# Matmuls of zeros on TensorE ahead of and between the first transposes of a fused attention and FFN block

### What is the reference?

```python
x = x + attn(layernorm(x))      # qkv = n @ Wqkv + bqkv; causal softmax(q k^T / 8) v; @ Wproj + bproj
x = x + ffn(layernorm(x))       # n @ W^T + b + (n @ V_r) @ C^T
```

### What does the change do?

VectorE zeroes one half of the last p_sb buffer (128 x 512, bf16) after its other constants. TensorE waits for that and for `ones`, runs 26 matmuls of 512 columns with the zeros as moving operand into pv_d (nothing reads what they write), and then starts its list. Behind the transposes of tiles 0 and 1 it runs six more each; the semaphore that releases the copy of the tile is raised by the last transpose, ahead of the six.

```diff
+        s_zero = E(nc.semaphore("s_zero"))
...
+            def turning(count):
+
+                for _ in range(count):
+                    e.matmul(pv_d[0:64, :], ones[:], p_sb[:, P_BUFS - 1, 0, :], start=True, stop=True)
+
+            pe.wait_ge(s_const, 2)
+            pe.wait_ge(s_zero, 1)
+            turning(26)
             for s in steps:
...
                         for c in range(KC):
                             i = e.transpose(bank_bf(n)[:, c * 128:(c + 1) * 128], xn_of(t)[:, c * 128:(c + 1) * 128], id_b[:])
                         i.then_inc(s_u, 1)
+                        if t < 2:
+                            turning(6)
...
             e.memset(ones[:], 1.0).then_inc(s_const, 1)
+            e.memset(p_sb[:, P_BUFS - 1, 0, :], 0.0).then_inc(s_zero, 1)
```

### What does the profiler show before the change?

One profiled execution on the slowest core, in us unless ns is written; L12 is line 12 of the kernel. 1 busy time (PEld: TensorE's weight loads), 2 busy tenths in 40 slices (PEclk: granted clock), 3 DMA queues, 4 the chain that ended last, 5 costly groups with the idle time before them and its releaser, 6 DMA issues.

```text
span 577.2 us, 12563 instructions; the slowest of 8 cores (571.9 to 577.2 us)
## 1 busy us (share of the span) xinstructions
PE 533.3 (92%) x4545; PEld 246.6 (43%) x4545; DVE 259.8 (45%) x409; ACT 344.7 (60%) x482; POOL 178.6 (31%) x207
## 2 busy tenths in 40 slices
PE   1789899899899999999999999999999999999986
PEld 1344444444344444444444443444444444444443
DVE  5420356655455444333333255635444354443562
ACT  2452556665666665667767666767666575665151
POOL 1210355232121201110112143653535535343351
PEclk9989999999999999999999999999999999999999
DMA  8899900111122110100005464222122221111103
GB/s 180 193 170 163 150 1 2 39 37 37 38 56 56 37 38 1 37 2 2 1 2 79 70 139 81 74 74 68 43 74 76 73 76 74 41 72 40 70 2 145
DMA packets 18077, 37.73 MB, mean 65 GB/s; under 512 B 3401, under 2 KB 9569, under 8 KB 18017
## 3 DMA queue, kind: packets, MB, share of 16 engines
q1 hardware_dynamic: 7601, 26.31, 14.3%
q0 software_dynamic: 10416, 10.62, 13.3%
HBM read 39.15 MB, written 8.39 MB: 82 GB/s over the span
## 4 chain that ended last, share of the span: by engine, by line
PE 77%; ACT 6%; issue 6%; DVE 6%; DMA 4%; DVEq 0%; ACTq 0%; POOL 0%; SPq 0%; POOLq 0%
PE fb L594 36%; PE sc L672 12%; PE pv_o L690 9%; PE pv_d L694 8%; PE sc L597 6%; ACT p_sb L838 4%; PE fb L597 3%; DMA wv<-wqkv 2%; DMA k_fm<-x 1%; DVE stats L719 1%; DVE stats L720 1%; DMA x_in<-x 1%; PE fb L655 1%; ACT xn_b L816 1%; PE fb L643 1%
## 5 line engine op out<-in xcount | busy, mean ns | idle before, releaser
L838 ACT ACTIVATE p_sb<-sc 128x1024 bf16<-128x1024 f32 (+1 forms) x320 | 268.1, 891 | 119.9 <-PE sc L672 119.7
L565 POOL TENSOR_TENSOR p_sb<-p_sb,tri_sb 128x256 bf16<-128x256 bf16 x128 | 87.6, 696 | 281.2 <-ACT p_sb L838 280.2
L690 PE MATMUL pv_o<-p_sb,v_sb 128*64 128x512 bf16 (+3 forms) x640 | 111.4, 349 | 2.5 <-POOL p_sb L565 1.6
L694 PE MATMUL pv_d<-p_sb,ones 128*64 128x512 bf16 (+3 forms) x640 | 109.2, 347 | 0.0
L672 PE MATMUL sc<-qa,k_fm 64*128 64x512 bf16 (+3 forms) x640 | 91.6, 349 | 14.5 <-ACT p_sb L838 11.6
L594 PE MATMUL fb<-wv,xnt 128*64 128x512 bf16 x608 | 76.1, 383 | 1.3 <-DVE wq L793 0.9
L583 POOL TENSOR_TENSOR wq<-wq,bfn_bc 128x512 f32<-128x512 f32 x32 | 40.9, 1300 | 75.1 <-DVE xn_b L736 57.2
L594 PE MATMUL fb<-xnt,wk 128*64 128x512 bf16 x496 | 61.8, 383 | 0.9 <-DVE qa L771 0.9
L594 PE MATMUL fb<-xnt,wq 128*64 128x512 bf16 x496 | 60.9, 382 | 0.0
L672 PEld LDWEIGHTS sc<-qa,k_fm 64*128 64x128 bf16 x640 | 24.9, 93 | 77.0 <-issue 71.0
L690 PEld LDWEIGHTS pv_o<-p_sb,v_sb 128*64 128x64 bf16 x640 | 36.9, 110 | 33.8 <-issue 5.4
(11 more groups left out here) (83 smaller groups left out, 449.5 us busy)
## 6 DMA issues: line engine op xcount, KB each, us to landing
x_in<-x SPq DMA_DIRECT2D x22, 512.0 KB, 3.5
y<-wq SPq DMA_DIRECT2D x16, 512.0 KB, 2.6
xnt<-x SPq DMA_DIRECT2D x6, 512.0 KB, 3.7
k_fm<-x SPq DMA_DIRECT2D x4, 512.0 KB, 8.5
wq<-wqkv POOLq DMA_DIRECT2D x2, 1024.0 KB, 24.3
wk<-wqkv POOLq DMA_DIRECT2D x2, 1024.0 KB, 30.0
wq<-wffn POOLq DMA_DIRECT2D x1, 2048.0 KB, 17.6
wk<-wproj POOLq DMA_DIRECT2D x1, 2048.0 KB, 19.6
```

The source lines that it names most:

```text
L565: e.tensor_tensor(part, part, tri01[:].unsqueeze(1).broadcast_to((128, 2, 128)), ALU.mult).then_inc(s_mask, 1)
L690: e.matmul(pv_o[64 * hd:64 * hd + 64, off:512], v_sb[:, ki, (2 * p + hd) * 64:(2 * p + hd + 1) * 64], p_sb[:, n % P_BUFS, hd, off:512], st ...
L694: i = e.matmul(pv_d[64 * hd:64 * hd + 64, off:512], ones[:], p_sb[:, n % P_BUFS, hd, off:512], start=(ki == 0), stop=(ki == 4 * g + 3), ti ...
L838: e.activation(p_sb[:, n % P_BUFS, :, off:512], sc[:, n % 2, :, off:512], AF.Exp, bias=0.0, scale=0.125).then_inc(s_exp, 1)
```

### How fast was the old version?

| | before |
|---|---|
| median of 3 runs | 578.4 us |
| profiled execution, its own time | 578.71 us |
| its span (core 7, the slowest) | 577.2 us |
| spans of cores 0 to 7 | 571.9, 576.4, 575.0, 572.4, 575.4, 575.6, 575.9, 577.2 us |
| PE busy, share of the span | 533.3 us, 92% |
| chain of waits, by engine | PE 77%, ACT 6%, issue 6%, DVE 6%, DMA 4% |
| mean granted clock of cores 0 to 7 | 1.0, 0.997, 1.0, 1.0, 0.999, 0.996, 0.996, 0.997 |

### What did the forecast say?

The slowest core's start was taken as bound by input, then by TensorE from 30.33 us. The early gain gives 0 and the clock 0 to 0.7 us more: 578.7 us, range 577.2 to 580.0.

### Did it help?

Change in run time: +0.27%.

The changed kernel takes 580.1 us (median) against 578.6 us for the kernel before, which was timed again beside it: a ratio of 1.0027, 95% interval 1.0015 to 1.0039, so 0.9 to 2.3 us slower. Executions in which a whole die ran disturbed are left out of every ratio and mean here.

A forecast was written before the change was run, and what follows sets the result against it.

The forecast's parts named there:

- the loads of tiles 4 and 5 set the start: Start, slowest core: x loads and VectorE's norms bound it; an estimated 2 to 3 us saved earlier becomes a longer wait.
- the longer wait would cost clock: Emptied 24 to 27 us: clock already low at tile 5's transposes (30.33 us), for 3.5 to 5 us, costing 1.8 to 2.5.
- 0 to 0.7 us more than the slowest core paid already: Clock behind the waits for tiles 4 and 5: extra cost over the estimated 1.8 us in the kernel before.
- 1.8 us for one loss: Kernel before, 30 to 34 us: clock granted at 0.88 then 0.50, cost estimated from some 3.5 us at half speed.
- The side that it named as the strongest against it: TensorE's changed history keeps the slowest core's clock up through the waits: 1.8 us back, about 576.6 us; faster had chance 0.16.

### Why was the prediction wrong?

It said that on the slowest core the loads of tiles 4 and 5 set the start, so that whatever TensorE gains ahead of them turns into a longer wait. **Right.** On the slowest core the last V chain ahead of tile 4 started 2.3 us earlier, and the wait for tile 4 grew from 1.25 to 3.75 us; the transposes of tile 5 began at 28.87 us on the mean of the eight cores against 28.81.

It said that the longer wait would cost clock, since nothing is done in the open waits for tiles 4 and 5. **Right in mechanism.** With both waits filled by nineteen more matmuls of zeros, the time fell by about 1.9 us below the changed kernel's (ratio to the kernel before 0.9994 in place of 1.0027), and TensorE's stretch from the transposes of tile 5 to the first score matmul was 27.1 to 27.3 us on all eight cores, where it had been 28.7 to 28.8 on seven. This agrees with the Trainium skill, "TensorE: Matmul & The Clock Gate", section "What's actually happening": the slow clock is the resting state, and activity releases it.

It priced this at 0 to 0.7 us more than the slowest core paid already, and took 0.3. **This term was too small.** With the zeros written by GpSimd, so that VectorE has nothing more to do, the kernel was still slower by a ratio of 1.0020 (1.0005 to 1.0034), about 1.2 us, and the mean of all cores by 0.93 us. The prediction counted one stretch of low clock that would start somewhat earlier, and took 1.8 us for one loss. The runs showed another pair of sizes: the usual loss costs 1.4 us (28.7 us behind tile 5 against 27.3), and on the slowest core the low clock can last so long that it costs 2.8 (30.07 us). Such a long one was seen without the matmuls of zeros too, on one core of eight (29.78 us) with the memset alone.

It had **no term for the tail**, the time from the last attention matmuls to the end, which grew from about 40.8 to 41.1 us. A memset of one line, added to VectorE's list at the start, made one addition some 555 us later start 0.35 us late on every core, and the transposes of the second-last tile wait for what stands behind it in VectorE's list. With the memset alone, and no matmul of zeros, the delay is there; with the memset on GpSimd it is gone.

So the main cause of the outcome is the clock: the zeros let TensorE finish its early work sooner, that lengthens its wait for input that comes no sooner, and the low clock that follows costs about 1 us more than before (0.93 us on the mean of the cores, 1.2 by the ratio, with the zeros from GpSimd; nothing beyond the tail with both waits filled). The memset on VectorE adds 0.35 us. Together that is about 1.3 to 1.5 us, against 1.5 measured (0.9 to 2.3). The prediction of 578.7 us, 577.2 to 580.0, missed 580.1 by these two terms: the clock's, which was too small, and the tail's, which it did not have.

The side that it named as the strongest against it, that the clock would stay up through the waits, did not come about by this change. Most of that gain was there to be had by another: nine matmuls of zeros in the wait between tiles 4 and 5 alone, with none before, made the kernel faster than before by 0.0019 (0.0010 to 0.0029), about 1.1 us.

What stays open: how the 1 us divides, on the slowest core, between low stretches that last longer and more cores that have one. In the one profiled execution of the change its slowest core lost no more behind tile 5 than that of the kernel before (28.76 and 28.73 us). The mean granted clock, on record for every execution, narrows it. On the slowest core of the kernel before it is 0.996 or 0.997, as with the usual loss, in 30 of 46 executions, and 0.994, as on the core with 29.78 us, in 16. With the zeros from GpSimd it is 0.991 in nine of nine. In the profile of that kernel 0.991 belongs to the core with 30.07 us, which had also been at low clock behind the 26 zeros at the start; a longer low stretch there with the usual one behind tile 5 would give the same number, so this fits longer stretches and does not prove them. Open too is why one core loses the clock and another keeps it after nearly the same waits, 1.42 us for tile 4 and then 2.13 or 2.14 for tile 5: core 5 of the kernel before had 28.54 us, core 4 of the change 27.33. And why an addition of VectorE is late when one instruction more stands at the start of its list is not shown; instructions 256 and 512 records ahead of it in the list are late by the same 0.35 us.

### What carries over to other kernels?

Matmuls of zeros paid here where they filled the last wait before TensorE's long run on the critical path; in front of a wait that input sets, they only moved idle time, and made it long enough to cost more clock. Look for the wait that ends latest, fill that one, and measure the stretch behind it on every core. And try setup work on more than one engine: one more instruction at the start of VectorE's list made an addition late hundreds of microseconds on, and on GpSimd the same memset cost the tail nothing.

### What did the runs show of the hardware?

- One added VectorE instruction at the start delayed one later addition by 0.35 us, at the same instruction on all 8 cores of the change; the same tail, 41.1 us against 40.8, is on every core of the kernel with the memset alone, and on no core of the two kernels in which GpSimd writes the zeros. Two instructions 256 and 512 records earlier in VectorE's list are late by the same 0.35 us.
- The clock was lost behind two short waits: on the slowest core of the kernel before, 1.25 us and 2.13 us with 0.61 us of transposes between them were followed by a granted clock of 0.50. On cores 2 and 4 of the kernel before, which waited 2.13 us for tile 5 and none and 0.50 us for tile 4, they were not: their stretch from the transposes of tile 5 to the first score matmul stayed at 27.23 and 27.39 us. The lengths of the waits do not settle it: with the memset alone core 1 lost the clock after 0.37 and 2.13 us (28.74 us), and core 4 of the change kept it after 1.42 and 2.13 us (27.33 us).
- The clock also fell behind the 26 zeros on three cores of eight of the change. On core 0 of the change, 1.87 us after their end, the first six zeros took 2.14 us, where core 5 took 1.48 for the same six:

```profile
11.60 0.61 PE L626 MATMUL fb<-id_b,v_sb 128*128 128x128 bf16 x8 [1.87 <-DVE v_sb L748]
12.13 2.14 PE L605 MATMUL pv_d<-p_sb,ones 128*64 128x512 bf16 x6
14.21 1.04 PE L626 MATMUL fb<-id_b,v_sb 128*128 128x128 bf16 x8
```
